# The last three expert tiles' results added by TensorE, one group's sums on GpSimd, fills and first fetches moved

**Profiler page.** The page is one execution under the profiler, slowest core; times in us unless marked ns, Lnnn a source line. Parts: engine busy times, 40 slices in busy tenths (PEclk is TensorE's granted clock), DMA queues, the critical chain, the costliest instruction groups (busy, mean ns, idle before and its releaser), DMA issues.

```text
span 151.9 us, 3648 instructions
## 1 busy us (share of the span) xinstructions
PE 128.0 (84%) x966; PEld 106.3 (70%) x969; DVE 84.0 (55%) x404; ACT 74.6 (49%) x234; POOL 77.5 (51%) x93
## 2 busy tenths in 40 slices
PE   6979998987968939999999699999999999997000
PEld 2345795544524419998999599999999999996000
DVE  1961889999989673365644324444444444447602
ACT  3044636574825624726556446666666666664000
POOL 8830000017777777727777776555555555555400
PEclk9986999999999996599999999999999999999955
DMA  4930950001113995958979899988888984390552
GB/s 115 288 130 0 319 233 6 0 0 35 55 55 76 287 312 139 316 115 231 286 181 307 251 277 310 255 254 238 236 255 232 255 243 130 69 387 7 164 182 69
DMA packets 18003, 27.72 MB, mean 183 GB/s; under 512 B 2985, under 2 KB 10286, under 8 KB 17856
## 3 DMA queue, kind: packets, MB, share of 16 engines
q1 hardware_dynamic: 13312, 19.06, 44.4%
q10 hardware_dynamic: 2400, 4.20, 8.3%
q0 software_dynamic: 2272, 4.24, 7.8%
HBM read 21.60 MB, written 6.33 MB: 184 GB/s over the span
## 4 chain that ended last, share of the span: by engine, by line
PE 51%; DVE 18%; DMA 16%; SPq 6%; issue 4%; ACT 3%; POOLq 0%; POOL 0%; DVEq 0%
PE zb L1011 21%; PE yb L1022 20%; DMA xrow<-rows 6%; DMA xT<-x_t 5%; DVE st L599 3%; SPq L321 3%; PE tb L1002 3%; DVE xg L619 3%; SPq L326 2%; DMA y<-ys 2%; DVE x L626 2%; DMA ys<-ysb,xrow 2%; DVE mv L602 1%; DVE st_t L636 1%; PE zb L865 1%
## 5 line engine op out<-in xcount | busy, mean ns | idle before, releaser
L528 ACT ACTIVATE act<-zb,wst 128x128 f32<-128x128 f32 x156 | 44.6, 369 | 33.5 <-PE zb L1011 31.0
L413 POOL DMA_INDIRECT ys<-ysb,xrow x39 | 38.6, 989 | 27.0 <-DVE ysb L801 23.7
L402 POOL DMA_INDIRECT rows<-packed_rows,slot x32 | 31.0, 969 | 34.8 <-issue 31.5
L1011 PE MATMUL zb<-hT,wst 128*128 128x128 f32 x312 | 42.4, 280 | 0.7 <-issue 0.5
L1022 PE MATMUL yb<-w_sb,act 128*128 x312 | 42.1, 279 | 0.0
L1011 PEld LDWEIGHTS zb<-hT,wst 128*128 128x128 f32 x312 | 38.8, 195 | 1.1 <-issue 1.1
L1022 PEld LDWEIGHTS yb<-w_sb,act 128*128 128x128 f32 x312 | 38.8, 196 | 0.1
L795 DVE TENSOR_TENSOR yb<-yb,wst 128x128 f32<-128x128 f32 x39 | 11.4, 291 | 38.4 <-PE yb L1022 38.4
L846 PE MATMUL tb<-warm_b 128*128 128x512 bf16 x74 | 20.7, 423 | 1.6 <-DVE warm_b L557 1.5
L846 PEld LDWEIGHTS tb<-warm_b 128*128 128x128 bf16 x77 | 7.8, 107 | 9.7 <-issue 3.0
L790 DVE COPY hT<-tb 128x128 f32<-128x128 f32 x39 | 11.1, 284 | 5.6 <-PE tb L1002 5.5
(11 more groups left out here) (152 smaller groups left out, 125.3 us busy)
## 6 DMA issues: line engine op xcount, KB each, us to landing
wst<-wpack SPq DMA_DIRECT2D x39, 322.0 KB, 4.2
xrow<-rows SPq DMA_DIRECT2D x39, 65.0 KB, 3.7
w_sb<-w ACTq DMA_DIRECT2D x1, 2048.0 KB, 7.4
y<-ys SPq DMA_DIRECT2D x4, 512.0 KB, 4.1
xT<-x_t SPq DMA_DIRECT2D x1, 768.0 KB, 8.2
result<-x ACTq DMA_DIRECT2D x3, 256.0 KB, 2.2
ys<-ysb,xrow POOLq DMA_INDIRECT x39, 3.7
rows<-blank ACTq DMA_DIRECT2D x8, 65.0 KB
```

The costliest lines, as they stand in the source:

```text
L402: gp.indirect_dma_start(out=rows.rearrange("q p c -> (q p) c"), out_offset=bass.IndirectOffsetOnAxis(ap=slot[:, i, k:k + 1].bitcast(U32), ...
L413: gp.indirect_dma_start(out=ys[:, :], out_offset=bass.IndirectOffsetOnAxis(ap=xrow[j % NX][:, D:D + 1].bitcast(U32), axis=0), in_=ysb[j % ...
L528: sc.activation(act_t[j % 2][:, f, :], zb[j % 2][:, f * P:(f + 1) * P], ACT.Relu, bias=b1[:, f:f + 1]).then_inc(act_a, 1)
L1011: mm = te.matmul(zb[j % 2][:, f * P:(f + 1) * P], wst[j % NW][:, f * P:(f + 1) * P], hT[j % 2][:, :], start=True, stop=True)
```

**Starting point.**

- median of 3 runs: 151.95 us (151.0 to 152.19)
- profiled execution: 153.53 us, span 151.9 us
- busy: PE 128.0 us (84%), DVE 84.0, POOL 77.5, ACT 74.6
- granted PE clock, 10 to 15 us: 0.66
- granted PE clock, 55 to 60 and 60 to 65 us: 0.84 and 0.50
- granted PE clock, 15 to 55 and 70 to 140 us: 1.00
- DVE busy in each 5 us from 15 to 50 us: 4.09 to 4.83 us
- one `first` or `second` (8 PE instructions) in the chain, 88 to 138 us: 0.89 us
- one sum of 128x512 on DVE: 0.685 us

**Task.**

```python
# layer 0
hidden = gelu(x @ down_W.T + down_b)                      # 32 wide
hidden = where(valid, hidden @ expert_W[idx].T + expert_b[idx], hidden) + domain_emb[idx]
x = layernorm(hidden @ up_W.T + up_b + x) * ln_gamma + ln_beta
# layer 1
h = layernorm(x) * ln_g + ln_b
h = (h - h.mean(1)) * rsqrt(h.var(1) + 1e-8) * gamma + beta   # gamma, beta of the subject
gates, idx = top_k(softmax(h @ router_w), 2); gates /= gates.sum(-1)
hid = relu(h @ exp_w1[e] + exp_b1[e])                     # 128 -> 512, per chosen expert
y = sum over the two experts of gate * (hid @ exp_w2[e] + exp_b2[e])
return x + y
```

**Patch.** The results of tiles 36, 37 and 38 no longer go through `ys`. The kernel relies on all of their rows that matter belonging to the last group or having their place in `ys` zeroed: for each of them DVE builds a 0/1 matrix from the rows' token numbers (a new column of `rows`), and PE multiplies it with `ysb` into a PSUM bank, which DVE adds to the last group. The last group's part of `ys` is zeroed at the start, and its load waits for tiles up to 35 alone. POOL makes the third group's two sums. More `keep_busy` products stand between PE's pieces of the routing, two behind `down(0)`, and the second table's lookup moves ahead of tile 0's transpose. Fewer weights are issued ahead of a stage's first rows.

```diff
-ROW = D + 2
+ROW = D + 3
+DIRECT = 3
-AHEAD = (5, 4, 4)
+AHEAD = (2, 4, 1)
...
+            sp.wait_ge(y_zero, 1)
+            sp.dma_start(y_v[G - 1], y[:, G - 1].rearrange("p c h k d -> p c (h k d)")).then_inc(ys_zeroed, 16)
...
-                sp.wait_ge(sent[i], 16 * len(range(i, TILES, NY)))
+                at = (TILES - DIRECT + i) % NY
+                sp.wait_ge(sent[at], 16 * len(range(at, TILES - DIRECT, NY)))
             load_y(G - 1)
...
+            gp.memset(y[:, G - 1], 0.0).then_inc(y_zero, 1)
...
-            for j in range(TILES):
+            pool.wait_ge(ys_zeroed, 16)
+            for j in range(TILES - DIRECT):
...
+            pool.wait_ge(ld_y[G - 2], 16)
+            for k in range(2):
+                if k:
+                    pool.wait_ge(pool_sum, 1)
+                gp.tensor_tensor(x1[:, G - 2], x1[:, G - 2], y[:, G - 2, :, :, k, :].rearrange("p c h d -> p (c h) d"), ALU.add)\
+                  .then_inc(pool_out if k else pool_sum, 1)
...
             act.dma_start(w2_sb[:, :, :, :], w2).then_inc(ld_second, 16)
+            act.dma_start(last_ids_sb[:, :], last_ids).then_inc(ld_last, 16)
...
             second_moments(3)
+            minus_mean(3)
             place(2)
-            minus_mean(3)
             table_used(1)
+            table_pick(1)
             over_time(3)
-            table_pick(1)
...
+            def choose_rows(i):
+                j = TILES - DIRECT + i
...
+                v.tensor_scalar(taker[i][:, :], last_ids_sb[:, :], xrow[j % NX][:, D + 2:D + 3], None, ALU.is_equal)\
+                 .then_inc(taker_done, 1)
...
-                if j >= TILES - 3 and j < TILES - 1:
-                    add_y(0, j - (TILES - 3))
-
-            for g in range(1, G):
-                for k in range(2):
-                    add_y(g, k)
+                if TILES - 9 <= j < TILES - 9 + DIRECT:
+                    choose_rows(j - (TILES - 9))
+                if j == TILES - 3:
+                    add_y(0, 0)
+                if j == TILES - 2:
+                    add_y(0, 1)
+                    add_y(1, 0)
+
+            add_y(1, 1)
+            add_y(G - 1, 0)
...
+            v.tensor_tensor(x1[:, G - 1], x1[:, G - 1], y[:, G - 1, :, :, 1, :].rearrange("p c h d -> p (c h) d"), ALU.add)\
+             .then_inc(sum_done, 1)
+            dve.wait_ge(sum_done, G)
+            dve.wait_ge(direct_done, 1)
+            v.tensor_tensor(x1[:, G - 1], x1[:, G - 1], direct_ps, ALU.add).then_inc(out_done, 1)
...
             down(0)
+            keep_busy(2)
...
-            keep_busy(4)
+            keep_busy(7)
             logits(0)
-            keep_busy(4)
+            keep_busy(6)
             ranks(0)
             keep_busy(6)
             transpose_hn(1)
-            keep_busy(13)
+            keep_busy(16)
             logits(1)
-            keep_busy(5)
+            keep_busy(6)
             ranks(1)
             keep_busy(4)
             transpose_hn(2)
             number(0)
+            keep_busy(10)
+            look_up(0)
             keep_busy(6)
-            look_up(0)
-            keep_busy(4)
             logits(2)
             keep_busy(6)
             ranks(2)
-            keep_busy(8)
+            keep_busy(6)
             number(1)
             transpose_hn(3)
             keep_busy(4)
+            look_up(1)
+            keep_busy(5)
...
+            def add_direct(i):
...
+                pe.wait_ge(taker_done, i + 1)
+                pe.wait_ge(ysb_done, TILES - DIRECT + i + 1)
+                for t in range(TI):
+                    mm = te.matmul(direct_ps[:, t, :], taker[i][:, t * P:(t + 1) * P], ysb[(TILES - DIRECT + i) % NY][:, :],
+                                   start=(i == 0 and t == 0), stop=(i == DIRECT - 1 and t == TI - 1))
...
             turn(0)
-            look_up(1)
+            keep_busy(2)
             first(0)
...
                 second(j)
+                if j > TILES - DIRECT:
+                    add_direct(j - (TILES - DIRECT) - 1)
+            add_direct(DIRECT - 1)
```

More of the change, by code:

```diff
@@ L86, with program @@
 ROUTE, ROUTE_N = packing([("before", P), ("region", E), ("full_at", 1), ("open_at", 1), ("own_e", E), ("q_id", 1), ("q_expert", 1),
-                          ("iota_t", TILES), ("dest", 2 * NT)])
+                          ("iota_t", TILES), ("dest", 2 * NT), ("token", 2 * NT)])
 WPACK, WPACK_N = packing([("w1", FF), ("b1", FC), ("b2", D)])
-def program(nc, x_t, ids, adapt, style, route, wpack, w2, out, rows, ys):
+def program(nc, x_t, ids, adapt, style, route, wpack, last_ids, w2, out, rows, ys):
     ctx = ExitStack()
@@ L134, in program @@
         iota_t = part(route_sb, ROUTE, "iota_t")
-        dest = part(route_sb, ROUTE, "dest")
+        dest, token = part(route_sb, ROUTE, "dest"), part(route_sb, ROUTE, "token")
         dom_f = sb("dom_f", [P, B])
@@ L227, in program @@
         y = sb("y", [P, G, GB, H, 2, D])
+        last_ids_sb = sb("last_ids_sb", [P, N])
+        taker = [sb(f"taker_{i}", [P, N]) for i in range(DIRECT)]
         zb = [bank(f"zb{i}") for i in range(2)]
@@ L254, in program @@
         nth_ps, nth_late_ps = bB[:, 290:291], bB[:, 291:292]
+        direct_ps = bA[:, :].rearrange("p (i d) -> p i d", d=D)
         def table_ps(n, which):
@@ L292, in program @@
         ld_y = [sem(f"ld_y{g}") for g in range(G)]
+        y_zero, ys_zeroed, ld_last = sem("y_zero"), sem("ys_zeroed"), sem("ld_last")
+        taker_done, direct_done = sem("taker_done"), sem("direct_done")
+        pool_sum, pool_out = sem("pool_sum"), sem("pool_out")
         sum_done, out_done, stored = sem("sum_done"), sem("out_done"), sem("stored")
@@ L351, in _ @@
             for i in range(NY):
-                sp.wait_ge(sent[i], 16 * len(range(i, TILES, NY)))
+                at = (TILES - DIRECT + i) % NY
+                sp.wait_ge(sent[at], 16 * len(range(at, TILES - DIRECT, NY)))
             load_y(G - 1)
-            sp.wait_ge(out_done, G)
+            sp.wait_ge(out_done, G - 1)
             sp.dma_start(out_v[G - 1], x1_v(G - 1)).then_inc(stored, 16)
@@ L394, in _ @@
                            dest[:, :, None].bitcast(I32)).then_inc(consts_done, 1)
+            gp.tensor_copy(packed_rows[:, :, :, D + 2:D + 3].rearrange("p n k c -> p (n k) c"), token[:, :, None]).then_inc(consts_done, 1)
             def scatter(g):
@@ L405, in scatter @@
                         in_=packed_rows[:, i, k, :], in_offset=None).then_inc(scattered[2 * g + n // TI], 16)
-            pool.wait_ge(consts_done, 4)
+            pool.wait_ge(consts_done, 5)
             for g in range(G):
                 scatter(g)
-            for j in range(TILES):
+            pool.wait_ge(ys_zeroed, 16)
+            for j in range(TILES - DIRECT):
                 pool.wait_ge(ld_row[j % NX], 16 * (j // NX + 1))
@@ L542, in _ @@
             for g in range(G - 1):
-                act.wait_ge(out_done, g + 1)
+                if g < G - 2:
+                    act.wait_ge(out_done, g + 1)
+                else:
+                    act.wait_ge(pool_out, 1)
                 act.dma_start(out_v[g], x1_v(g)).then_inc(stored, 16)
@@ L801, in gated @@
                 v.tensor_scalar(ysb[j % NY][:, :], yb2[j % 2][:, :], xrow[j % NX][:, D + 1:D + 2], None, ALU.mult).then_inc(ysb_done, 1)
+            def choose_rows(i):
+                j = TILES - DIRECT + i
+                if i == 0:
+                    dve.wait_ge(ld_last, 16)
+                dve.wait_ge(ld_row[j % NX], 16 * (j // NX + 1))
+                v.tensor_scalar(taker[i][:, :], last_ids_sb[:, :], xrow[j % NX][:, D + 2:D + 3], None, ALU.is_equal)\
+                 .then_inc(taker_done, 1)
             def add_y(g, k):
@@ L831, in _ @@
                     table_out(2)
-                if j >= TILES - 3 and j < TILES - 1:
-                    add_y(0, j - (TILES - 3))
-            for g in range(1, G):
-                for k in range(2):
-                    add_y(g, k)
+                if TILES - 9 <= j < TILES - 9 + DIRECT:
[7 more added lines that the diff above has]
+            add_y(G - 1, 0)
+            dve.wait_ge(sum_done, G - 1)
+            v.tensor_tensor(x1[:, G - 1], x1[:, G - 1], y[:, G - 1, :, :, 1, :].rearrange("p c h d -> p (c h) d"), ALU.add)\
[3 more added lines that the diff above has]
+            v.tensor_tensor(x1[:, G - 1], x1[:, G - 1], direct_ps, ALU.add).then_inc(out_done, 1)
         @block.tensor
@@ L1024, in second @@
                 mm.then_inc(y_done, 1)
+            def add_direct(i):
+                if i == 0:
+                    pe.wait_ge(logits_taken, G)
+                pe.wait_ge(taker_done, i + 1)
[3 more added lines that the diff above has]
+                                   start=(i == 0 and t == 0), stop=(i == DIRECT - 1 and t == TI - 1))
+                if i == DIRECT - 1:
+                    mm.then_inc(direct_done, 1)
             expert = {}
@@ L1116 @@
         "iota_t": np.tile(np.arange(TILES, dtype=np.float32), (P, 1)),
```

(3 more changed lines are left out.)

**Effect.** The kernel now needs 4.5% less time.

The changed kernel takes 145.68 us (median of 4 runs, 144.32 to 150.4) against 152.07 us for the kernel before (median of 4 runs, the three above and one more): a ratio of 0.9553, with a 95% interval of 0.945 to 0.9656, 6.4 us less. The profiled execution took 145.96 us, its span is 144.1 us. The profiled executions of the kernel before and, further down, of the kernels with the front alone, with one weight ahead and with five ahead are among their slower ones, which the ratios leave out, so traces serve here for distances and for the order of things, and run times for totals.

A forecast was written before the change was run, and what follows sets the result against it. The prediction took PE to bound the tile loop, with a DVE chain ahead and a string of transfers behind; 3.4 + 3.5 + 1.0, about 8 us, gave 144.0 us, range 141.0 to 147.5.

The forecast's parts named there:

- The end: After the last tiles: last group's load waits for tile 35's scatter, not tile 38's; one sum more; end 3.4 us earlier.
- The clock: PE's two half-clock dips: if fills hold the clock, 3.5 us together, after half a microsecond off for moved DVE work.
- the first stretch: PE's half clock from 11 to 14 us: fills holding the clock give 1.5 us to the DVE chain.
- the second stretch: PE's half clock from 59 to 65 us: fills holding the clock give about 2.5 us to PE's first tiles.
- The third stage: Third stage's rows come behind one weight fetch instead of four, removing PE's 1.15 us wait: 1 us.
- The earlier first rows: Tile 0's rows: earlier arrival brings little, as DVE frees itself for tile 0 only after the last group's affine step.
- The half microsecond taken off for DVE's moved work: Last group's norm: moved DVE work may delay it by half a microsecond, subtracted from the clock's gain.

The follow-up runs named there:

- the front alone: Kernel before plus added fills, moved lookup and sums, and fewer weight fetches ahead, keeping its own tail (all 39 tiles scattered, all sums on DVE): 151.15 us, ratio 0.98.
- one weight ahead: Changed kernel with one weight fetch instead of four ahead of the second stage's first rows (tiles 5 to 12): 146.6 us, ratio 0.9488 to the kernel before.
- five ahead: Changed kernel with the old keep_busy numbers and five weight fetches instead of two ahead of the first rows: 147.29 us, ratio 0.9587 to the kernel before.
- the tail's change alone: Kernel before plus direct products for the last three tiles, the last group's zeroing and POOL's third-group sums: 148.05 us, ratio 0.9685.

**Why the total was right and its parts were not.**

The forecast was 144.0 us (141.0 to 147.5), as a sum of 3.4 us at the end, 3.5 us from the clock and 1.0 us at the third stage; 145.68 us was measured. The main cause of the gain is the end: with the tail's change alone the kernel took 148.05 us against 152.82, 4.8 us less, and the stretch from tile 36's bias sum to the end takes 11.06 us there and 11.03 us in the changed kernel, instead of 15.06 before and 15.23 with all but the tail's change. That is 4.0 of the 7.8 us between the traces before and after.

- **The end, forecast 3.4 us, measured 4.0.** The mechanism was right: the load of the last group no longer waits for the last three tiles' scatters and is issued at 135.05 us instead of 144.31. The term was mis-sized, since I let the load set the end and added one sum behind it. The load is hidden; DVE's row of 128x512 sums, 0.68 to 0.69 us each, sets the end. That POOL makes the third group's two sums is no part of the gain: with them back on DVE the kernel took 144.15 us, and the end behind tile 36 is 11.05 us long, against 11.03. POOL's sums hold up two gates on DVE by 1.32 and 0.69 us (1.61 and 0.98 instead of 0.29), 2.0 us against the 1.37 us of the two sums that DVE is spared. The page "SBUF — State Buffer" of the Trainium skill says in "Who interferes with whom" that VectorE and GpSimd share a pair of SBUF ports under an exclusive lock; the longer gates agree with that.

- **The clock, forecast 3.5 us, of which the added fills gave nothing that can be told from zero.** The step that failed is that fills (products on PE whose results nobody reads) are needed in the first stretch, 11 to 14 us, and that the full clock they hold in the first tiles passes to the end. With the fills taken back to the old numbers the kernel took 145.15 us, the changed one 145.68.

  In the first stretch the clock was 1.00 without the added fills too, in that trace and in that of the tail alone. What these share with the changed kernel is POOL's added zeroing of 128x1024 numbers (5.55 to 6.51 us): a small DVE operation beside it takes 2.00 us instead of 1.12, PE's first combination moves from 8.09 to 8.76 us, and PE is busy for 0.64 and 0.98 us between 9 and 10 us, where it was busy for 0.08 us before. That this is what keeps the clock up is not shown: without the added fills and with five weights ahead, the zeroing was there and PE was busy for 0.95 us between 9 and 10 us, and still the clock was 0.53 from 11 to 14 us. The 1.5 us forecast for this stretch did come, whatever kept the clock up: DVE's first moments start at 14.27 us instead of 15.88, and POOL's scatters at 32.27 us instead of 33.79.

  In the second stretch the fills do hold the clock and bring tile 2 to 64.13 us instead of 66.19, but there PE only arrives sooner at tile 5's rows. SP issues these at 60.59 us with the fills and at 60.71 us without, behind POOL's scatters, one in 1.25 us, and their load takes 5.1 us. PE idles 1.80 us, then runs at half clock (0.52) from 67 to 70 us, and by tile 4 it is behind the kernel without the added fills (72.02 and 70.49 us). With the fills and all sums on DVE, PE waited 1.4 us in the same place, the clock stayed at 1.00, and tile 4 stood at 69.80 us: even then 0.7 of the 2.2 us won at tile 2 were left. The page "TensorE: Matmul & The Clock Gate" of the Trainium skill tells, in "HAM oscillation — how this bites in real kernels", of waits for transfers that throw TensorE back to the slow clock for the products that follow; the half clock behind the wait of 1.80 us agrees, the full clock behind that of 1.4 us shows that not every such wait does it.

- **The third stage, forecast 1.0 us, measured 1.7.** From tile 10 to tile 11 the kernel before needs 3.62 us and the changed one 1.89. In all traces with one weight ahead of the rows instead of four the wait is gone. How much of the 1.7 us this brings is open: with the tail's change alone and still four weights ahead, the two tiles were 2.37 us apart.

- **The earlier first rows, forecast to bring little.** The reason given was wrong: DVE's affine step of the last group was said to hold tile 0. In the kernel before that step ends at 56.54 us, and PE has waited 2.26 us for tile 0's rows when it starts at 56.69, so that the rows came last already there:

```profile
56.20 0.34 DVE L653 SCALAR_TENSOR_TENSOR aff_b<-shift_t,rstd_t,beta 128x1 f32<-128x1 f32 x2
...
56.69 0.33 PE L1002 MATMUL tb<-adapt_sb,xrow 128*128 128x128 f32 x1 [2.26 <-DMA xrow<-rows]
```

  In the changed kernel the step ends at 54.55 us, and late rows would cost more. How much is not settled. With five weight fetches ahead instead of two, in the kernel without added fills, it took 147.29 us instead of 145.15, and PE waited 2.39 us for tile 0's rows. But of the 2.17 us by which tile 0's first product is later there, 1.16 are lost ahead of the first weight fetch, in a trace whose clock fell from 11 to 14 us; the other 1.0 us is an estimate of what the rows cost, from these two traces. The ratios to the kernel before, 0.9587 and 0.9536, lie 0.8 us apart and within each other's intervals.

- **The half microsecond taken off for DVE's moved work** did not show: the last group's affine step came 1.99 us earlier, more than the 1.61 us by which the whole chain did (first moments at 14.27 instead of 15.88 us).

So the mechanism at the end was right, and the total came out nearly right in part by luck. Between the traces before and after, the stretch up to tile 4 gave 2.04 us where 3.5 were forecast from the fills, and the added fills are not what brought it; the third stage gave 1.73 us for 1.0 and the end 4.03 for 3.4.

**What to carry to other kernels.**

Ask of each stretch made faster what its consumer waits for next: 5.6 us won at tile 2 were 2.0 us at tile 4, because PE then waited 1.80 us for rows that come from POOL's chain of scatters, and ran at half clock behind that wait. Where the clock held behind such a wait, 4.3 us were left at tile 4. Where the end is a scatter and a load of its result, send the last pieces by another way (here by products into PSUM); but then count the operations of the engine that adds them up. Work moved from VectorE to GpSimd is no gift while both run: set the stretched operations against the time saved.

**What the runs showed of the hardware.**

- A sum of two 128x512 tiles took 0.68 us on DVE; the two on POOL took 1.30 and 1.75 us, beside DVE's work. A POOL memset stretched a DVE operation on 16x8 numbers to 2.00 us: it started at 4.68 us, during one memset, and ended at 6.68 us, 0.17 us after the next. Before, with that next memset absent, it ended at 5.80 us, 0.17 us after the first (the kernel before, then the changed one):

```profile
4.67 0.96 POOL L376 MEMSET M<- 128x1024 f32 x1
4.68 1.12 DVE L562 TENSOR_SCALAR oh_d<-dom_c,adapt_sb 16x8 f32<-16x8 f32 x1
...
4.68 2.00 DVE L587 TENSOR_SCALAR oh_d<-dom_c,adapt_sb 16x8 f32<-16x8 f32 x1
...
5.55 0.96 POOL L389 MEMSET y<- 128x1024 f32 x1
```

- The clock behind the same wait differed: after 1.80 us of waiting for tile 5's rows it was 0.52 from 67 to 70 us, after 1.4 us of it, in the kernel with all sums on DVE, it stayed at 1.00. Three runs of the changed kernel have mean granted clocks of 0.982, 0.995 and 0.982 at 145.96, 144.32 and 145.4 us: the one with the higher clock is 1.1 and 1.6 us shorter.
- Added fills did not always hold the clock in the first 30 us: with the front alone it was 0.70 from 15 to 20 us and 0.61 from 20 to 25, with one weight ahead 0.78 and 0.54.
